# Band of the relative attention read by halves of heads, fewer clears, own values and relative products in other places

## The chip, the cores and the metric

One Trainium2 chip, all 8 of its cores, one launch. The metric is the device time of the slowest core in microseconds (us), as the median of the runs shown; the profile is of one execution, and its span runs from the first to the last instruction of a core.

## What is computed

Four sequences of 512 tokens with 128 features pass through one Macaron block: half of a feed-forward layer, a relative attention, half of the same feed-forward layer again, each behind a layer norm and added to the input.

```
...
    logits = xt @ gate_w.T
    scores = jax.nn.softmax(logits, axis=-1)
    topk_w, topk_i = jax.lax.top_k(scores, K)
    comb = jnp.zeros((T, E), x.dtype).at[jnp.arange(T)[:, None], topk_i].add(topk_w)
    for e in range(E):
        y = y + comb[:, e:e + 1] * _swiglu(xt, w1[e], w2[e], w3[e])
    return y + _swiglu(x, sw1, sw2, sw3)
...
    logits = jnp.einsum('bhqd,bhkd->bhqk', q, k) * scale
    pos = _rel_pos_logits(q_pos, rel_emb).reshape(b, H, n, n)
    probs = jax.nn.softmax(logits + pos, axis=-1)
    out = jnp.einsum('bhqk,bhkd->bhqd', probs, v)
...
x = x + 0.5 * _L0_ffn_ref(_layernorm(x, axis=-1), ...)
x = x + _L0_attn_ref(_layernorm(x, axis=-1), ...)
x = x + 0.5 * _L0_ffn_ref(_layernorm(x, axis=-1), ...)
```

There are 8 experts (2 of them weighted per token, the others with weight 0) with 352 hidden rows each, a shared expert with 192, and 16 heads of 8 features. The learned relative embedding covers distances up to 99; logits beyond it get -1e8. For each query and head there are 199 products with the embedding, one per distance; added to the logits of the keys they lie along a diagonal band, shifted by one key from each query to the next.

## The kernel before

**Tiling.** Each core owns 256 tokens of one sequence (two tiles of 128 queries) and computes the first half-layer for a halo of 100 further keys too. The two cores of a sequence mirror each other. The band also needs q at other tokens ("afar": two tiles), whose relative products each core computes for itself. So there are three jobs of the feed-forward layer: job 0 of 356 columns (the two afar tiles and the halo), job 1 of the 256 own tokens, job 2 of the own tokens after the attention. Weights are split in a high and a low part, and three products make one.

**Rounds.** A job has 24 units of up to 128 hidden rows, one per round. Round i has on TensorE (PE) six up products (lines 1051, 1052, 1055), on ScalarE the activation (877), on VectorE the product g (744), on POOL the weighting with the expert's share (`weigh`, 599), and on TensorE two down products (1093) of the unit five rounds before. Jobs 0 and 1 run through as rounds 0 to 47 and five more.

**The order is written out by hand.** `all_steps` lists the whole program as steps, with `put` hanging a step on a round; each engine walks the list and issues its own share of it. An instruction that waits holds all that stand behind it on its engine. SP (SyncE) has a list of its own: the input loads, `shares(0)`, `shares(1)`, the writes of the relative products, the reads of the band, `shares(2)`, the output.

**Shares.** The gates of job 0 end in a table `comb`. In round `ROWS_AT[0]` (5) TensorE turns it (`rows`, 1069) and ScalarE copies it (`comb_rows`, 895). `shares(0)` on SP waits for this copy, writes it to DRAM (527) and reads it back broadcast to all partitions (537) for experts 4 to 7, used from round 17 on. Experts 0 to 3 get their shares from TensorE instead (`spread`, 1075); the first three in round 5.

**Relative products.** After job 0 the tiles are normalised (POOL `rsqrt` 586, VectorE `scale` 672, round 31 and 32), turned (`turned 0`, 1109, round 34), projected to q (`proj afar`, 1118), spread by one-hot picks to one head in each group of partitions (`pick afar`, 1127 and 1128), and multiplied with the relative embedding in 16 pieces (1144), which ScalarE and VectorE copy to `rl`. SP writes `rl` to DRAM in rows that each start one element later than a plain layout (548, 8 DMAs, the DRAM array `rel_rows`), and reads it back (559, 4 DMAs for each tile of queries, 32 queries by 16 heads by up to 227 keys each) into `band`, so that the rows lie along the diagonal. The cells of `band` that no read covers must hold -1e8: POOL clears the whole of it in 12 memsets (`clear`, 615), after the weights, which used that memory, have been split.

**Heads.** Behind job 1 come the own tokens' norm, turns, projections of k and q, nine warm-up products that read nothing new (`warm`, 1015), the picks of k and q, and then the heads in groups of four: dots (1165), scores (VectorE 794, which adds the band and takes the maximum; the first of each tile of queries waits for all four reads of that tile), `low` (subtracting the maximum: VectorE 802 for even heads, POOL 620 for odd ones), turns (TensorE 1178), exp (ScalarE 968), and the products with the values (1197). The own values (`("v", 1)`: TensorE 1135, VectorE 780) stand between the dots and the turns of the first group. Turn 1 waits until the last user of its PSUM bank has left it, which is this step. The attention ends with an addition to x (VectorE 817).

Of the kernel before, what the change touches and what calls it, by code (L numbers as in the profile page):

```python
# [12 lines left out]
P = 128  # L13
# [4 lines left out]
H, HD = 16, 8  # L18
# [65 lines left out]
ROWS_AT = [5, 22, 5]  # L84
# [12 lines left out]
WIN_AT = [KEYS[qt][0] - (qt * P - HALO) for qt in range(QT)]  # L97
KEY_TILES = [(KEYS[qt][0] + KEYS[qt][1] + P - 1) // P for qt in range(QT)]
# [6 lines left out]
CLEAR_PARTS = 8  # L105
CLEAR_LATE = 4
BAND_END = BAND_AT[-1]
CLEAR_AT = [(2 * WUP * i // CLEAR_PARTS, 2 * WUP * (i + 1) // CLEAR_PARTS) for i in range(CLEAR_PARTS)]
CLEAR_AT += [(2 * WUP + (BAND_END - 2 * WUP) * i // CLEAR_LATE, 2 * WUP + (BAND_END - 2 * WUP) * (i + 1) // CLEAR_LATE) for i in range(CLEAR_LATE)]

# [77 lines left out]
def head_steps():  # L188
# [6 lines left out]
    for g in range(GROUPS + 2):  # L195
        if g < GROUPS:
            n = ROWS_OF_HEADS * g
            steps += [("dot", n + i) for i in range(ROWS_OF_HEADS if g != 1 else 2)]
            steps += [("score", n), ("score", n + 1), ("low", n), ("low", n + 1), ("score", n + 2), ("score", n + 3), ("low", n + 2),
                      ("low", n + 3)]  # L200
            steps += {0: [("v", 1), ("warm", 8, COOL_BANK)], 1: [("fill", 1)], 2: [("xb",)]}.get(g, [])
        for half in range(2):
            steps += aside.get((g, half), [])
            if 0 < g <= GROUPS:
                n = ROWS_OF_HEADS * (g - 1) + 2 * half
                steps += [("turn", n), ("exp", n), ("turn", n + 1), ("exp", n + 1)]
                if g == 1 and half == 0:
                    steps += [("dot", ROWS_OF_HEADS + 2), ("dot", ROWS_OF_HEADS + 3)]
            if g > 1:
                steps.append(("pv", g - 2, half))  # L210
        if g > 1:
            steps += [("keep", *part) for part in KEEPS if part[0] * NJ + part[2] - 1 == g - 2]
        steps += aside.get((g, 2), [])
# [16 lines left out]
def all_steps():  # L230
# [6 lines left out]
    def put(*at):  # L237
        for i, kind in at:
            rounds[i].append(kind)
# [5 lines left out]
        *[(13 + 2 * i, ("pick_of", i)) for i in range(NJ + 1)], (30, ("pad",)), (30, ("fill", 0)))  # L245
    spread_out([("clear", i) for i in range(CLEAR_PARTS)], rounds, 20, 20 + 13)
    spread_out([("clear", CLEAR_PARTS + i) for i in range(CLEAR_LATE)], rounds, 34, 34 + 2 * CLEAR_LATE)

# [3 lines left out]
        (end + 2, ("scale", 2)), (end + 5, ("turned", 0)), (end + 6, ("proj", "afar")),  # L252
        (end + 8, ("pick", "afar", 0)), (end + 8, ("pick", "afar", 1)))
    put(*[(end + 9 + m // 2, ("piece", m)) for m in range(2 * PAIRS)])
# [8 lines left out]
    steps += [("warm", 12, DOT_BANK), ("scale", 3), ("scale", 4), ("turned", 1), ("warm", 4, DOT_BANK), ("proj", "k"), ("proj", "q"), ("warm", 9, DOT_BANK)]  # L263
# [61 lines left out]
def build_program(nc):  # L325
# [14 lines left out]
    with ExitStack() as ctx:  # L340
# [80 lines left out]
        s_rw = [[sem(f"s_rw{qt}_{j}") for j in range(NJ)] for qt in range(QT)]; s_sk = [sem(f"s_sk{qt}") for qt in range(QT)]  # L421
# [86 lines left out]
        def _(sp):  # L508
# [32 lines left out]
            sp.wait_ge(s_pad, 2)  # L541
            for qt in range(QT):
                for j in range(NJ):
                    for copied in s_rl:
                        sp.wait_ge(copied, qt * NJ + j + 1)
                    c0, c1 = (GROUP if j else 0) + j * 4 * HP, GROUP + (j + 1) * 4 * HP
                    dst = bass.AP(scratch.tensor, scratch.offset + qt * QS + c0, [[ROW + 1, P], [1, c1 - c0]])
                    sp.dma_start(dst, rl[:, c0:c1]).then_inc(s_rw[qt][j], 16)
            sp.wait_ge(s_neg, len(CLEAR_AT))
            for qt in range(QT):  # L550
                for written in s_rw[qt]:
                    sp.wait_ge(written, 16)
                for a in range(P // GROUP):
                    c0 = max(GROUP * a, WIN_AT[qt])
                    width = GROUP * a + QW - c0
                    src = bass.AP(scratch.tensor, scratch.offset + qt * QS + GROUP * a * (ROW + 1) + GROUP - 1 + c0 - GROUP * a,
                                  [[ROW, GROUP], [HP, H], [1, width]])
                    dst = skew[qt][GROUP * a:GROUP * (a + 1), :, c0 - WIN_AT[qt]:c0 - WIN_AT[qt] + width]
                    sp.dma_start(dst, src).then_inc(s_sk[qt], 16)  # L559
# [7 lines left out]
        def _(pool):  # L567
# [41 lines left out]
            def clear(i):  # L609

                if i == 0:

                    for done in s_wlo:
                        pool.wait_ge(done, len(PARTS))
                nc.gpsimd.memset(band[:, CLEAR_AT[i][0]:CLEAR_AT[i][1]], NEG).then_inc(s_neg, 1)

# [29 lines left out]
        def _(dve):  # L646
# [138 lines left out]
            def score(n):  # L785
                qt, h = divmod(n, H)
                k0, count = KEYS[qt]
                if h == 0:
                    dve.wait_ge(s_sk[qt], 16 * (P // GROUP))
                    dve.wait_ge(s_fill, FILLS[qt])  # L790
# [500 lines left out]
```

## Time and profile before

| | |
|---|---|
| median of 3 runs | 173.29 us (173.1 to 173.99) |
| the profiled execution, on the device | 172.56 us |
| its span on the slowest core (core 2) | 170.7 us |
| spans of the eight cores | 161.9 to 170.7 us |
| busy on core 2: PE, DVE, ACT, POOL | 159.6, 96.8, 83.5, 86.0 us |
| share of the chain of waits on core 2: PE, DMA, DVE | 70%, 12%, 8% |

PE is TensorE's matmuls, PEld its weight loads, DVE is VectorE, ACT is ScalarE, POOL is GpSimd, SPq is the queue of DMAs that SP issues. Busy PE includes warm-up products and products at a reduced clock, so a busy engine is not one at its peak. A row of the timeline gives the start in us, how long the group of instructions took, the engine, its line, the operation with the names it writes and reads, the count, and in brackets how long the engine was idle before and what released it.

### The profile page before, as it was taken

What the parts mean: (1) busy time and instruction counts of PE and PEld (TensorE: products, weight loads), DVE (VectorE), ACT (ScalarE), POOL (GpSimd) and SP (SyncE); (2) the same over time, 40 slices, a digit from 0 to 9 for tenths busy, and PEclk for the clock granted to TensorE, in tenths of its full rate; (3) what the DMA queues carried; (4) which work ended last, traced back from release to release, by engine and by line L of the source; (5) the groups of instructions that cost most, each with busy time, mean ns of one, the idle gap of its engine ahead of it and who ended that gap; (6) DMA issues with size and microseconds to landing.
All of it is one profiled execution on the core that took longest, in us unless ns stands there. A gap on an engine that the chain in (4) does not pass through costs nothing.

```text
span 170.7 us, 3298 instructions; the slowest of 8 cores (161.9 to 170.7 us)
## 1 busy us (share of the span) xinstructions
PE 159.6 (94%) x1086; PEld 132.7 (78%) x1086; DVE 96.8 (57%) x286; ACT 83.5 (49%) x202; POOL 86.0 (50%) x123
## 2 busy tenths in 40 slices
PE   6888599999999999999999898999999889999992
PEld 6676488888888798999987775555776788999980
DVE  1569725759999676365634359456672356233321
ACT  3364446587762344667624324434656445453430
POOL 3433468969789489774432015323330104748550
PEclk9999789999999999999999997556999999999998
DMA  4799994500002800049999999200000000400001
GB/s 125 152 278 319 325 320 152 128 8 0 4 2 46 201 0 0 4 161 262 228 174 215 197 203 203 51 0 0 4 2 4 0 0 2 127 0 0 6 2 31
DMA packets 10641, 16.79 MB, mean 98 GB/s; under 512 B 712, under 2 KB 7808, under 8 KB 10496
## 3 DMA queue, kind: packets, MB, share of 16 engines
q1 hardware_dynamic: 10480, 16.47, 40.2%
q8 instruction: 9, 0.15, 0.4%
q10 hardware_dynamic: 144, 0.11, 0.2%
q14 instruction: 8, 0.07, 0.1%
HBM read 12.60 MB, written 3.98 MB: 97 GB/s over the span
## 4 chain that ended last, share of the span: by engine, by line
PE 70%; DMA 12%; DVE 8%; ACT 3%; issue 2%; SPq 2%; POOL 2%; DVEq 0%; POOLq 0%; ACTq 0%
PE bank L1093 18%; PE bank L1051 10%; PE bank L1052 9%; PE bank L1055 9%; PE bank L1178 8%; DMA band<-rel_rows 8%; PE bank L1197 5%; DMA band<-w_in 4%; DVE g L744 2%; PE bank L1165 2%; PE bank L1144 1%; POOL g L599 1%; PE bank L1075 1%; SPq L559 1%; ACT w_hi L851 1%
## 5 line engine op out<-in xcount | busy, mean ns | idle before, releaser
L599 POOL TENSOR_TENSOR g<-g,weight 128x256 f32<-128x256 f32 (+1 forms) x66 | 53.7, 830 | 29.8 <-DVE g L744 21.3
L1051 PE MATMUL bank<-xhi,w_hi 128*128 128x256 f32 (+1 forms) x144 | 54.6, 379 | 1.3 <-ACT xhi L856 0.7
L744 DVE TENSOR_TENSOR g<-th,bank 128x256 f32<-128x256 f32 (+1 forms) x66 | 29.3, 457 | 33.8 <-ACT th L877 32.6
L877 ACT ACTIVATE th<-bank 128x256 f32<-128x256 f32 (+1 forms) x72 | 29.6, 411 | 38.1 <-PE bank L1055 36.2
L1093 PE MATMUL bank<-g,w 128*128 128x256 f32 (+1 forms) x144 | 47.1, 415 | 0.1
L1055 PE MATMUL bank<-xlo,w_hi 128*128 128x256 f32 (+1 forms) x144 | 43.0, 299 | 0.0
L1052 PE MATMUL bank<-xhi,w_lo 128*128 128x256 f32 (+1 forms) x144 | 42.9, 298 | 0.0
L1051 PEld LDWEIGHTS bank<-xhi,w_hi 128*128 128x128 f32 x144 | 27.1, 188 | 6.4 <-DVE g L744 1.7
L1052 PEld LDWEIGHTS bank<-xhi,w_lo 128*128 128x128 f32 x144 | 27.2, 189 | 3.2 <-issue 0.4
L1055 PEld LDWEIGHTS bank<-xlo,w_hi 128*128 128x128 f32 x144 | 27.1, 188 | 0.3 <-DVE xlo L678 0.3
L1093 PEld LDWEIGHTS bank<-g,w 128*128 128x128 f32 x144 | 23.0, 191 | 1.6 <-issue 0.6
L968 ACT ACTIVATE g<-bank 128x256 f32<-128x256 f32 (+1 forms) x32 | 13.1, 436 | 15.7 <-PE bank L1178 15.3
L586 POOL TENSOR_TENSOR rstd<-ve,mhalf 128x1 f32<-128x1 f32 (+2 forms) x7 | 4.7, 671 | 16.8 <-DVE ve L663 16.8
L581 POOL TENSOR_TENSOR w_lo<-band,w_hi 128x384 fp32r<-128x384 f32 (+4 forms) x9 | 8.1, 909 | 9.0 <-ACT w_hi L851 9.0
L1015 PE MATMUL bank<-small 128*128 128x128 f32 x82 | 11.3, 274 | 0.0
L851 ACT CAST w_hi<-band 128x384 fp32r<-128x384 f32 (+4 forms) x18 | 8.0, 468 | 6.2 <-DMA band<-w_in 6.1
L794 DVE CUSTOM_DVE_ANT_0 weight<-bank,band 128x328 f32<-128x328 f32 x16 | 7.3, 495 | 5.4 <-PE bank L1165 5.4
L620 POOL TENSOR_SCALAR sc<-sc,smax 128x228 f32<-128x228 f32 x8 | 3.8, 472 | 12.8 <-DVE smax L794 12.8
L620 POOL TENSOR_SCALAR weight<-weight,smax 128x328 f32<-128x328 f32 x8 | 4.9, 610 | 10.6 <-DVE smax L794 10.6
L1197 PE MATMUL bank<-g,v 128*32 128x128 f32 (+1 forms) x160 | 9.9, 325 | 0.0
L1015 PEld LDWEIGHTS bank<-small 128*128 128x128 f32 x82 | 9.3, 141 | 0.7 <-issue 0.5
L672 DVE TENSOR_SCALAR xn<-x,mv,rstd 128x128 f32<-128x128 f32 x12 | 7.3, 642 | 3.2 <-POOL rstd L586 3.2
(110 smaller groups left out, 212.6 us busy)
## 6 DMA issues: line engine op xcount, KB each, us to landing
rel_rows<-rl SPq DMA_DIRECT2D x6, 462.0 KB, 7.0
band<-rel_rows SPq DMA_DIRECT2D x4, 462.0 KB, 12.2
band<-w_in SPq DMA_DIRECT2D x4, 384.0 KB, 10.0
weight<-shares SPq DMA_DIRECT2D x3, 512.0 KB, 5.6
sc<-pick_in SPq DMA_DIRECT2D x1, 1024.0 KB, 17.6
rel_rows<-rl SPq DMA_DIRECT2D x2, 478.0 KB, 5.4
w<-w_in SPq DMA_DIRECT2D x2, 384.0 KB, 10.3
weight<-shares SPq DMA_DIRECT2D x1, 712.0 KB, 7.1
```

Source lines behind the costliest of these rows:

```text
L599: nc.gpsimd.tensor_tensor(gc[0:m, at, 0:w], g[0:m, n % G_RING, 0:w], weight[0:m, UNITS[u][0][0], 0:w], ALU.mult).then_inc(s_gc, 1)
L744: nc.vector.tensor_tensor(to, th[0:m, n % TH_RING, 0:w], h3, ALU.mult).then_inc(s_g, 1)
L851: nc.scalar.copy((w1_hi, w3_hi)[n][:, c], whole).then_inc(s_whi[n], 1)
L877: nc.scalar.activation(th[0:m, n % TH_RING, 0:w], bank[0:m, b1, c1:c1 + w], ACT.Silu).then_inc(s_th, 1)
L968: nc.scalar.activation(pT[:, n % PT_RING, 0:w], bank[:, TURN_BANK + n % 2, 0:w], ACT.Exp, scale=-1.0).then_inc(s_pT, 1)
L1015: nc.tensor.transpose(bank[:, b, 0:P], ident, ident)
L1051: mm(out, hi_w[:, cols], hi_x, start=True, stop=False)
L1052: mm(out, lo_w[:, cols], hi_x, start=False, stop=False)
L1055: ins = mm(out, hi_w[:, cols], lo_x, start=False, stop=True)
L1093: mm(bank[:, Y_BANK, 0:w], w2[0:m, u, :], hidden, start=(u == 0), stop=(u == NU - 1)).then_inc(s_y, 1)
L1178: ins = nc.tensor.transpose(bank[:, TURN_BANK + n % 2, i * P:(i + 1) * P], sc[qt][:, score_slot(n), i * P:(i + 1) * P], ident)
L1197: ins = mm(bank[VW * row:VW * (row + 1), O_BANK[part], j * P:(j + 1) * P], v[0:m, kt, n % H, :], pT[0:m, n % PT_RING, kt * P:(kt + 1) * P] ...
```

## The change

Five edits in one:

1. `ROWS_AT[0]` goes from 5 to 9: turning and copying job 0's shares, and with it `shares(0)` on SP, come four rounds later.
2. The 12 clears of the whole band give way to 6 of only the columns that no read covers (`OPEN`: 8 heads by 96 or 97 columns each), in rounds 16 to 26. `pad` and `fill` move ahead of them, from round 30 to 28 and 27.
3. Each read of the band becomes two, for heads 0 to 7 and 8 to 15, with a semaphore for each half of a tile; the first score of each half waits for that half. Order of the queue: all writes, then tile 0's first half, its second, tile 1's first half, its second.
4. `("v", 1)` moves from between dots and turns of the first group to ahead of the picks; four warm-up products behind it take the place of nine.
5. `turned 0`, `proj afar`, `pick afar` and the pieces move one round ahead.

```
-ROWS_AT = [5, 22, 5]
+ROWS_AT = [9, 22, 5]
...
+OPEN = [(qt, h, c0, c1) for qt in range(QT) for c0, c1 in ((0, (P - GROUP if WIN_AT[qt] == 0 else 0)), (QW - WIN_AT[qt], KEYS[qt][1]))
+        if c1 > c0 for h in (0, H // 2)]
...
-            steps += {0: [("v", 1), ("warm", 8, COOL_BANK)], 1: [("fill", 1)], 2: [("xb",)]}.get(g, [])
+            steps += {0: [("warm", 8, COOL_BANK)], 1: [("fill", 1)], 2: [("xb",)]}.get(g, [])
...
-        *[(13 + 2 * i, ("pick_of", i)) for i in range(NJ + 1)], (30, ("pad",)), (30, ("fill", 0)))
-    spread_out([("clear", i) for i in range(CLEAR_PARTS)], rounds, 20, 20 + 13)
-    spread_out([("clear", CLEAR_PARTS + i) for i in range(CLEAR_LATE)], rounds, 34, 34 + 2 * CLEAR_LATE)
+        *[(13 + 2 * i, ("pick_of", i)) for i in range(NJ + 1)], (28, ("pad",)), (27, ("fill", 0)))
+    put(*[(16 + 2 * i, ("clear", i)) for i in range(len(OPEN))])
...
-        (end + 2, ("scale", 2)), (end + 5, ("turned", 0)), (end + 6, ("proj", "afar")),
-        (end + 8, ("pick", "afar", 0)), (end + 8, ("pick", "afar", 1)))
-    put(*[(end + 9 + m // 2, ("piece", m)) for m in range(2 * PAIRS)])
+        (end + 2, ("scale", 2)), (end + 4, ("turned", 0)), (end + 5, ("proj", "afar")),
+        (end + 7, ("pick", "afar", 0)), (end + 7, ("pick", "afar", 1)))
+    put(*[(end + 8 + m // 2, ("piece", m)) for m in range(2 * PAIRS)])
...
-    steps += [("warm", 12, DOT_BANK), ("scale", 3), ("scale", 4), ("turned", 1), ("warm", 4, DOT_BANK), ("proj", "k"), ("proj", "q"), ("warm", 9, DOT_BANK)]
+    steps += [("warm", 12, DOT_BANK), ("scale", 3), ("scale", 4), ("turned", 1), ("warm", 4, DOT_BANK), ("proj", "k"), ("proj", "q"), ("v", 1), ("warm", 4, DOT_BANK)]
...
+            def read(qt):
+                for part in range(SK_HALVES):
+                    h0, h1 = part * H // SK_HALVES, (part + 1) * H // SK_HALVES
+                    for written in s_rw[qt][part * NJ // SK_HALVES:(part + 1) * NJ // SK_HALVES]:
+                        sp.wait_ge(written, 16)
+                    for a in range(P // GROUP):
+                        c0 = max(GROUP * a, WIN_AT[qt])
+                        width = GROUP * a + QW - c0
+                        src = bass.AP(scratch.tensor, scratch.offset + qt * QS + GROUP * a * (ROW + 1) + GROUP - 1 + c0 - GROUP * a + h0 * HP,
+                                      [[ROW, GROUP], [HP, h1 - h0], [1, width]])
+                        dst = skew[qt][GROUP * a:GROUP * (a + 1), h0:h1, c0 - WIN_AT[qt]:c0 - WIN_AT[qt] + width]
+                        sp.dma_start(dst, src).then_inc(s_sk[qt][part], 16)
...
-                nc.gpsimd.memset(band[:, CLEAR_AT[i][0]:CLEAR_AT[i][1]], NEG).then_inc(s_neg, 1)
+                qt, h, c0, c1 = OPEN[i]
+                nc.gpsimd.memset(skew[qt][:, h:h + H // 2, c0:c1], NEG).then_inc(s_neg, 1)
...
+                if h % (H // SK_HALVES) == 0:
+                    dve.wait_ge(s_sk[qt][h // (H // SK_HALVES)], 16 * (P // GROUP))
                 if h == 0:
-                    dve.wait_ge(s_sk[qt], 16 * (P // GROUP))
                     dve.wait_ge(s_fill, FILLS[qt])
```

Line numbers of the changed kernel are 3 to 7 higher than before. On POOL around the norm of the afar tiles (`rstd` of three tiles; L599 and L604 are the weightings), before:

```order
L599 TENSOR_TENSOR g<-g,weight 128x256
L615 MEMSET band 128x752
L599 TENSOR_TENSOR g<-g,weight 128x256
L615 MEMSET band 128x752
L586 TENSOR_TENSOR rstd<-ve,mhalf 128x3
L599 TENSOR_TENSOR g<-g,weight 128x256 x3
L615 MEMSET band 128x720
L599 TENSOR_TENSOR g<-g,weight 128x256 x2
L615 MEMSET band 128x720
```

and after:

```order
L580 MEMSET sc0 128x8x28
L611 MEMSET rl 128x32
L612 MEMSET rl 128x16x32
L604 TENSOR_TENSOR g<-g,weight 128x256 x3
L591 TENSOR_TENSOR rstd<-ve,mhalf 128x3
L604 TENSOR_TENSOR g<-g,weight 128x256 x19
L591 TENSOR_TENSOR rstd<-ve,mhalf 128x1 x2
```

No clear is left among the weightings there. On TensorE in rounds 33 and 34 (the transposes are those of `small,xn`; up products read `xhi` and `xlo`, down products `g,w2`), before:

```order
L1093 MATMUL bank<-g,w2 128x256
L1051 MATMUL bank<-xhi,w1_hi 128x256
L1052 MATMUL bank<-xhi,w1_lo 128x256
L1055 MATMUL bank<-xlo,w1_hi 128x256
L1051 MATMUL bank<-xhi,w3_hi 128x256
L1052 MATMUL bank<-xhi,w3_lo 128x256
L1055 MATMUL bank<-xlo,w3_hi 128x256
L1093 MATMUL bank<-g,w2 128x256
L1109 MATMUL bank<-small,xn 128x128 x3
L1051 MATMUL bank<-xhi,w1_hi 128x256
```

and after:

```order
L1100 MATMUL bank<-g,w2 128x256
L1116 MATMUL bank<-small,xn 128x128 x3
L1058 MATMUL bank<-xhi,w1_hi 128x256
L1059 MATMUL bank<-xhi,w1_lo 128x256
L1062 MATMUL bank<-xlo,w1_hi 128x256
L1058 MATMUL bank<-xhi,w3_hi 128x256
L1059 MATMUL bank<-xhi,w3_lo 128x256
L1062 MATMUL bank<-xlo,w3_hi 128x256
L1100 MATMUL bank<-g,w2 128x256
L1125 MATMUL bank<-xnT_afar,wide 128x256
```

The transposes stand ahead of round 34's products instead of behind them. On VectorE at the start of the heads (the rows that take a band are scores, `lo` is the end of the projections), before:

```order
L761 SCALAR_TENSOR_TENSOR lo<-bank,bks,hi 128x256
L761 SCALAR_TENSOR_TENSOR lo<-bank,small,hi 128x256
L767 TENSOR_SCALAR k<-bank 128x2x256 x2
L794 ISA sc0,smax<-bank,band 128x228
...
L802 TENSOR_SCALAR sc0<-sc0,smax 128x228
L780 TENSOR_TENSOR v<-bank,wide 128x32x8
L794 ISA sc0,smax<-bank,band 128x228
```

and after:

```order
L767 SCALAR_TENSOR_TENSOR lo<-bank,bks,hi 128x256
L767 SCALAR_TENSOR_TENSOR lo<-bank,small,hi 128x256
L786 TENSOR_TENSOR v<-bank,wide 128x32x8
L773 TENSOR_SCALAR k<-bank 128x2x256 x2
L801 ISA sc0,smax<-bank,band 128x228
```

The addition of the values comes ahead of the picks of k instead of behind the first four scores.

## Rows read from the trace of the kernel before

**Rows 1.** The list of cores: span, mean granted clock of TensorE.
```profile
core 2: 170.7 us, clock 0.947
...
core 5: 162.0 us, clock 1.000
```

**Rows 2.** Timeline of core 2: the first score (start, duration, engine, line, operation).
```profile
101.10 0.40 DVE L794 CUSTOM_DVE_ANT_0 sc<-bank,band 128x228 f32<-128x228 f32 x1 [1.31 <-DMA band<-rel_rows]
```

**Rows 3.** Timeline of core 5, the start of the heads.
```profile
96.91 0.38 PE L1165 MATMUL bank<-k,q 32*128 32x228 f32 x4
...
97.22 0.71 PE L1135 MATMUL bank<-wide,xnT_keys 128*128 128x128 f32 x4
97.46 0.40 DVE L794 CUSTOM_DVE_ANT_0 sc<-bank,band 128x228 f32<-128x228 f32 x1 [0.23 <-PE bank L1165]
...
99.23 0.42 DVE L780 TENSOR_TENSOR v<-bank,wide 128x256 f32<-128x256 f32 x1
...
99.70 0.44 PE L1178 MATMUL bank<-small,sc 128*128 128x128 f32 x2 [0.23 <-DVE v L780]
```

**Rows 4.** Line 817, the additions that end the attention: core 2, then core 5.
```profile
L817 DVE TENSOR_TENSOR x<-bank,xb x2: 284/288/292, 126.5 to 134.3; 128x128 f32<-128x128 f32 x2
...
L817 DVE TENSOR_TENSOR x<-bank,xb x2: 282/287/292, 117.8 to 125.6; 128x128 f32<-128x128 f32 x2
```

**Rows 5.** Windows, core 2 twice, then core 5: us; PE, PEld, DVE, ACT, POOL; clock, DMA, GB/s.
```profile
100.00:105.00 5.00, 4.00 (x28) 2.78 (x27) 3.90 (x21) 1.45 (x5) 1.49 (x4) 0.98 1.14 203
105.00:118.00 13.00, 13.00 (x94) 7.70 (x91) 7.14 (x36) 4.93 (x14) 4.60 (x10) 0.50 0.23 42
...
105.00:118.00 13.00, 13.00 (x155) 8.67 (x155) 10.80 (x48) 7.44 (x19) 5.33 (x10) 1.00 0.01 2
```

**Rows 6.** Timeline of core 2: the first dots.
```profile
99.47 0.38 PE L1165 MATMUL bank<-k,q 32*128 32x228 f32 x4
```

**Rows 7.** Timeline of core 2: rows and spread products of round 5.
```profile
18.56 0.27 PE L1069 MATMUL bank<-small,spread 128*24 128x128 f32 x1 [1.57 <-DVE spread L726]
...
19.18 0.62 PE L1075 MATMUL bank<-small,spread 128*128 128x128 f32 x3 [0.34 <-ACT comb_rows L895]
```

**Rows 8.** Timeline of core 2, SP's queue: issues of the share table and the band.
```profile
19.15 1.12 SPq L527 DMA_DIRECT2D shares<-comb_rows  x3
28.05 0.40 SPq L537 DMA_DIRECT2D weight<-shares  x1
...
85.28 13.43 SPq L559 DMA_DIRECT2D band<-rel_rows  x8
```

**Rows 9.** The chain of waits of core 2: down products of rounds 9 and 17.
```profile
28.61 0.60 PE bank L1093 x2
...
41.82 0.60 PE bank L1093 x2
```

**Rows 10.** DMA issues of core 2: count, KB each, us from issue to landing.
```profile
band<-rel_rows SPq DMA_DIRECT2D x4, 462.0 KB, 12.2
...
weight<-shares SPq DMA_DIRECT2D x1, 712.0 KB, 7.1
...
band<-rel_rows SPq DMA_DIRECT2D x1, 262.0 KB, 9.1
```

**Rows 11.** Timeline of core 2, rounds 33 and 34.
```profile
63.41 2.12 POOL L599 TENSOR_TENSOR g<-g,weight 128x256 f32<-128x256 f32 x3
63.55 2.70 DVE L672 TENSOR_SCALAR xn<-x,mv,rstd 128x128 f32<-128x128 f32 x3 [0.16 <-POOL rstd L586]
63.62 0.47 PE L1051 MATMUL bank<-xhi,w_hi 128*128 128x256 f32 x1
...
64.76 0.47 PE L1051 MATMUL bank<-xhi,w_hi 128*128 128x256 f32 x1
...
65.47 0.70 POOL L615 MEMSET band<- 128x720 f32 x1
...
66.40 0.52 PE L1109 MATMUL bank<-small,xn 128*128 128x128 f32 x3
```

More of the change, by code:

```diff
@@ L103 @@
 FILLS = [sum((k0 > 0) + (k0 + count < KEY_TILES[qt] * P) for qt, (k0, count) in enumerate(KEYS[:n + 1])) for n in range(QT)]
[L105 to L109, printed above, removed]
+SK_HALVES = 2
 VW = 32
@@ L420, in build_program @@
         s_r, s_rl = sem("s_r"), [sem("s_rl_scalar"), sem("s_rl_vector")]
-        s_rw = [[sem(f"s_rw{qt}_{j}") for j in range(NJ)] for qt in range(QT)]; s_sk = [sem(f"s_sk{qt}") for qt in range(QT)]
+        s_rw = [[sem(f"s_rw{qt}_{j}") for j in range(NJ)] for qt in range(QT)]; s_sk = [[sem(f"s_sk{qt}_{part}") for part in range(SK_HALVES)] for qt in range(QT)]
         s_s, s_sc, s_t, s_pT, s_pv = (sem(f"s_{n}") for n in ("s", "sc", "t", "pT", "pv"))
@@ L540, in _, with write @@
             shares(1)
-            sp.wait_ge(s_pad, 2)
-            for qt in range(QT):
+            def write(qt):
                 for j in range(NJ):
@@ L548, in _ @@
                     sp.dma_start(dst, rl[:, c0:c1]).then_inc(s_rw[qt][j], 16)
-            sp.wait_ge(s_neg, len(CLEAR_AT))
-            for qt in range(QT):
[L551 to L559, printed above, removed]
+            def read(qt):
[10 more added lines that the diff above has]
+                        sp.dma_start(dst, src).then_inc(s_sk[qt][part], 16)
+            sp.wait_ge(s_pad, 2)
+            for qt in range(QT):
+                write(qt)
+            sp.wait_ge(s_neg, len(OPEN))
+            for qt in range(QT):
+                read(qt)
             shares(2)
```

## The prediction

> **What bounds the kernel now.** I begin with the list of cores. The slowest sets the time, and core 2 takes 170.7 us where core 5 takes 162.0, at mean granted clocks of 0.947 and 1.000 [rows 1]. The work is the same on every core, so the 8.7 us between them are waits and clock, and I look for where they arise. The first score of the attention starts at 101.10 on core 2 and at 97.46 on core 5 [rows 2, 3]; the last addition of the attention starts at 134.3 and 125.6 [rows 4]. From score to addition that is 33.2 and 28.14 us: 5.06 of the 8.7 are lost inside the heads, 3.6 ahead of them. The table of windows shows the loss inside: from 105 to 118 core 2 has a granted clock of 0.50 (1.2 of 2.4 GHz) and issues 94 matmuls, core 5 has 1.00 and 155 [rows 5]. Ahead of the fall, from 100 to 105, TensorE of core 2 is busy 4.00 of 5.00 us, the only thin spot there. The reader is to see that the thin spot has a cause: the dots of core 2 were issued at 99.47 [rows 6], and VectorE stood 1.31 us until the band landed [rows 2]; TensorE, behind four scores, had nothing but warm-up products. Core 5 had its dots at 96.91 and its score 0.55 later, at once [rows 3]. So the landing of the band on the slowest core costs its wait, and in its wake the clock.
>
> **The sum goes against the profiled execution**: span 170.7, and 172.56 on the device, so 1.86 around it; the median of the runs, 173.29, lies 0.7 above that.
>
> **Rows and their shares four rounds later.** The three first spread products start at 19.18, released by ScalarE's copy of comb_rows; the rows products that this copy needs started at 18.56 [rows 7]. With rows gone from round 5 the spread products can start at 18.56: -0.62. In round 9 the rows products and the copy come back, 0.27 us of TensorE, which nothing then waits for at once: +0.1. I take -0.5 (ends 0 and -0.62). What pays is the share table: SP wrote it at 19.15 and issued its read at 28.05 [rows 8], because the write stood behind the input loads. Round 9 is at 28.61 and round 17, which first needs a share of that table, at 41.82 [rows 9]. After the change the write is issued at some 28.9. If it takes 2, the read is issued at 31 and lands 7.1 later [rows 10], at 38: free. If it takes 8.9 again, 45: TensorE waits 3. The loads are nearly through by then, so I take 0.
>
> **Clears.** Twelve memsets go and six smaller ones come, four of the twelve out of the rounds around the normalisation. POOL is not on the path where they stood; nothing for itself. The six stand in rounds 16 to 26, where a round lasts 13.21 / 8 = 1.65 [rows 9] and a weighing of 356 columns, by those of 256 (2.12 for three), some 1.0; of two rounds 1.3 is free, and a clear took 0.70 [rows 11]. Ends 0 and +0.5; I take 0.
>
> **Relative products a round sooner.** TensorE would reach the three transposes at 64.76, a round before their present 66.40 [rows 11]. But the third normalised tile ends at 63.55 + 2.70 = 66.25, 0.15 ahead of them. Those three instructions took 2.70; the third ended with the clear (65.47 to 66.17), the first two while POOL weighed. With the clear gone I let the third end as close behind the third weighing, which ends at 63.41 + 2.12 = 65.53: 65.61, transposes from 65.76 to 66.28. Round 34 has still to follow, 1.14 as the round from 63.62 to 64.76: it ends at 67.3, or 67.2 if it starts while the transposes drain. Before, round 34 and the transposes were through at 66.40 + 0.52 = 66.92. So +0.4. The ends: -0.5 if the tile is done by 64.76 (64.76 + 0.52 + 1.14 = 66.42), +1.14 if it still ends at 66.25. In exchange the pieces, their writes and the reads of the band are issued some 0.7 sooner, if SP's queue is not itself the limit.
> By the Trainium skill, "SBUF — State Buffer", section "Who interferes with whom", certain two-port VectorE instructions and GpSimd instructions exclude each other, the second waiting out the whole first. By that rule the next weighing, which takes the clear's place, could hold the tile too, and the sum would be up to 0.74 worse. The rows agree in so far as the third tile ended right behind a POOL instruction, and not in so far as the first two ended beside running weighings.
>
> **Band by halves of heads.** The reads are still issued behind all writes, now 16 of half the size, in the order tile 0 heads 0-7, heads 8-15, tile 1 the same. The first score needs 716 x 32 x 8 x 4 bytes = 0.73 MB in place of 1.47. At the 203 GB/s that the queue moved from 100 to 105 [rows 5] that is 3.6 us. Tile 0 took from 85.28 [rows 8] to 101.1; half of it, in proportion, is there at 93.2, and at 97.5 if later halves take half of the rest. Either is ahead of the dots. Then the score starts 0.55 behind the dots, as on core 5. The dots stand at 99.47 less 0.1 (terms above, -0.5 and +0.4): 99.92 in place of 101.10, **-1.2**. The waits added at heads 8 of each tile stop VectorE with its scores, and TensorE's turns behind them; but these heads come some 4 to 5 us behind the first, and the whole of tile 0 lands by 101: free.
>
> **Values in front of the picks.** On TensorE the four value products and four warm-up ones now stand where nine warm-up ones stood, so they cost nothing there. Between the first dots and turn 0 the value products go (0.71), and turn 1 no longer waits for VectorE's addition of the values (0.23) [rows 3]: together -0.94. VectorE now does this addition (0.42) in front of the k picks, where it delays picks, dots and score by at most that: -0.52 left. VectorE idles there in part for TensorE; I take **-0.55** (ends 0 and -0.94).
>
> **Clock.** With the score at once behind the dots, and turn 1 without a wait, core 2 looks as core 5 does there, which kept 1.00. I take the fall in the heads as gone: **-5.05**, the difference of [rows 4] less that of [rows 2, 3].
>
> Sum: 170.7 - 1.2 - 0.55 - 5.05 = 163.9; with 1.86, 165.8; half a microsecond more for the median: **166.3**. Of the 7 us five are clock, that is, a consequence which no instruction carries.
>
> **Rivals.**
> 1. The clock still falls in the heads of some core. Every core must be spared, and eight are drawn. Half as long a fall leaves 2.5: 168.8; the whole leaves 5.05: 171.3. For it: the thin stretch also has four scores between dots and turns, which stay. Against: core 5 had them without a fall. Chance 0.32.
> 2. Slower: the price of a read is its issue, not its bytes. SP took 13.43 us for eight, 1.68 each [rows 8]. At that price sixteen take 26.9, the first half of tile 1 is issued 13.4 behind, and scores wait at every half, some 8 us together less the rest of the gains: 174, and 179 with the fall; I say 176. It decides from about 1.2 us for an issue of half size. Against it: landing grows with size, 262 KB in 9.1 and 462 KB in 12.2 [rows 10], and the moved rate was steady, so the queue's issue looks held back by bytes. Chance 0.06. In the Trainium skill, "DMA: Bandwidth & Descriptors", section "Rules for kernel authors", small transfers are to be coalesced, with at least 1 MiB in one for full bandwidth. By this the halving would lose rate; here 203 GB/s came with pieces of 0.26 to 0.46 MB.
> 3. The third tile ends no sooner, as a weighing takes the clear's place. TensorE then stands 1.5 us at 64.8, and the clock falls there: 1.14 in place of 0.4 for the stand, +1.7 for a short fall (a third of the 5.05): 168.7. Chance 0.07.
> 4. The change doesn't do what it says: halves land together, as all sixteen share the same engines, so wait and fall stay, and only rows and values pay: 171.6 to 172.5. Chance 0.05.
>
> **How the numbers follow.** The forecast has 0.50. Its own range is 163.8 to 168: below, the ends of the terms (0.4 for the values, 0.9 for the tile, 0.5 for the median) give 164.5, and a part of the 3.6 us by which core 2 is behind core 5 ahead of the heads may go as well; above, +0.75 for the tile and a wait of the share table in part. The whole range goes up to 171.0, which takes in rival 3 and most of rival 1; a full fall, and rivals 2 and 4, are left out. A measurement of this kernel can tell some 0.5% from no change, 172.4 to 174.2. Faster: the forecast, rivals 1 and 3 nearly whole, a part of 4: 0.85. Within: the rest of 4 and a forecast that a late share table or tile eats up, 0.08. Slower: rival 2, and a little for its like, 0.07.
>
> **What the profile would show.** Right: first scores 0.5 to 0.6 behind the dots on every core, no wait for the band above 0.3 at any half; turn 1 without a wait for VectorE's values; granted clock near 1.00 between 100 and 120 everywhere; last addition some 28 us behind the first score on the slowest core; first spread products straight behind round 5's up products. Wrong: a half that is waited for by a microsecond or more at heads 8 or in tile 1 (rival 2); transposes of the normalised tiles that stand over a microsecond for VectorE (rival 3); a granted clock of 0.50 in the heads with no band wait ahead of it (rival 1), which would say that the wait was not the cause of the fall; an 8 us write of the share table, with round 17 late.

## The result, and the profile after

The changed kernel takes 166.1 us (median of 4 runs, 166.08 to 166.88); the kernel before, in 4 runs beside it, 173.19 (171.02 to 173.99). The ratio is 0.9665, with a 95% interval of 0.9554 to 0.9775: faster by 3.3%, and by 4.1% in the medians; the forecast was 166.3. The profiled execution took 166.08, with a span of 164.1 on its slowest core. The ratios here leave disturbed runs out; as the clock falls studied here also differ from run to run, medians of all runs stand beside them.

The list of cores of the changed kernel (span, mean granted clock), three of the eight:

```profile
core 0: 162.0 us, clock 1.000
core 1: 164.1 us, clock 0.975
...
core 4: 160.9 us, clock 0.999
```

The cores lie within 3.2 us where they lay within 8.8, and the slowest is another one [rows 1]. The start of the heads on core 0, from the timeline:

```profile
97.23 0.38 PE L1172 MATMUL bank<-k,q 32*128 32x228 f32 x4
...
97.78 0.40 DVE L801 CUSTOM_DVE_ANT_0 sc<-bank,band 128x228 f32<-128x228 f32 x1 [0.23 <-PE bank L1172]
...
98.90 0.73 PE L1185 MATMUL bank<-small,sc 128*128 128x128 f32 x4
```

The score follows the dots by 0.55, where core 2 of before stood for the band [rows 2, 6], and four turn products go in one run, where turn 1 stood for VectorE [rows 3]. On all eight cores dots and first score lie 0.55 or 0.56 apart. Line 824, the end of the attention, on cores 0 and 2:

```profile
L824 DVE TENSOR_TENSOR x<-bank,xb x2: 282/287/292, 117.8 to 125.5; 128x128 f32<-128x128 f32 x2
...
L824 DVE TENSOR_TENSOR x<-bank,xb x2: 286/290/293, 117.9 to 125.7; 128x128 f32<-128x128 f32 x2
```

From 97.78 to 125.5 are 27.7 us; the eight cores take 27.75 to 27.77, where before they took 28.1 to 33.2 [rows 4]. The windows of core 2, with the columns of [rows 5]:

```profile
100.00:105.00 5.00, 4.96 (x52) 3.03 (x50) 4.24 (x26) 2.77 (x9) 3.21 (x9) 1.00 1.13 213
105.00:118.00 13.00, 13.00 (x151) 8.62 (x154) 10.80 (x49) 7.37 (x20) 5.32 (x10) 1.00 0.15 30
```

From 105 to 118 there are 151 matmuls at a clock of 1.00, where there were 94 at 0.50. No core shows a fall in the heads. Apart from the last 2 us of a span, what is left is one early fall, as falls ahead of 25 us are called here, on core 1:

```profile
8.00:18.00 10.00, 9.76 (x43) 9.29 (x43) 7.12 (x19) 5.53 (x14) 2.95 (x3) 0.66 1.00 294
```

SP's queue on core 0, to be held against [rows 8], and the landing of the smaller issues, against [rows 10]:

```profile
26.10 1.01 SPq L524 DMA_DIRECT2D shares<-comb_rows  x3
28.06 0.40 SPq L534 DMA_DIRECT2D weight<-shares  x1
...
81.81 14.51 SPq L557 DMA_DIRECT2D band<-rel_rows  x16
```

```profile
band<-rel_rows SPq DMA_DIRECT2D x8, 231.0 KB, 9.3
...
weight<-shares SPq DMA_DIRECT2D x1, 712.0 KB, 4.2
```

On this core sixteen reads took 14.51 to issue, 0.91 each; over the eight cores it was 0.86 to 1.06, against 1.43 to 1.68 for one of twice the size before. But two stands (stops of an engine that waits) are new, shown on core 0. In the first, round 16, POOL waits for VectorE with the weighings behind it, and TensorE for a weighing; in the second, TensorE stands ahead of the transposes of round 33:

```profile
37.30 0.76 POOL L621 MEMSET band<- 128x776 f32 x1 [1.53 <-DVE w_lo L829]
...
39.02 0.86 PE L1100 MATMUL bank<-g,w 128*128 128x356 f32 x2 [0.32 <-POOL g L604]
...
60.69 2.80 POOL L604 TENSOR_TENSOR g<-g,weight 128x256 f32<-128x256 f32 x4
60.82 2.06 DVE L678 TENSOR_SCALAR xn<-x,mv,rstd 128x128 f32<-128x128 f32 x3 [0.15 <-POOL rstd L591]
...
61.80 0.59 PE L1100 MATMUL bank<-g,w 128*128 128x256 f32 x2
...
63.02 0.52 PE L1116 MATMUL bank<-small,xn 128*128 128x128 f32 x3 [0.64 <-DVE xn L678]
```

### The profile page after: what moved, and what is told of

It reads as the page before. It is cut to its first block, busy times and chain, and to the rows that moved or that the text cites. A ratio compares the mean times of both kernels' runs of the same rounds, so it can differ in the third digit from the quotient of the medians.

```text
span 164.1 us, 3290 instructions; the slowest of 8 cores (160.9 to 164.1 us)
## 1 busy us (share of the span) xinstructions
PE 154.4 (94%) x1081; PEld 131.2 (80%) x1081; DVE 93.1 (57%) x286; ACT 83.0 (51%) x202; POOL 83.4 (51%) x117
## 4 chain that ended last, share of the span: by engine, by line
PE 71%; DVE 10%; POOL 7%; issue 5%; DMA 2%; ACT 2%; DVEq 0%; POOLq 0%; ACTq 0%
PE bank L1100 17%; PE bank L1058 9%; PE bank L1059 9%; PE bank L1062 9%; PE bank L1185 7%; PE bank L1204 4%; POOL g L604 4%; DMA x<-x_in 2%; PE bank L1022 2%; PE bank L1172 2%; DVE xn L678 2%; DVE g L750 2%; PE bank L1151 2%; POOL rstd L591 2%; PE bank L1134 1%
## 5 line engine op out<-in xcount | busy, mean ns | idle before, releaser
L604 POOL TENSOR_TENSOR g<-g,weight 128x256 f32<-128x256 f32 (+1 forms) x66 | 54.7, 849 | 26.9 <-DVE g L750 21.9
L1100 PE MATMUL bank<-g,w 128*128 128x256 f32 (+1 forms) x144 | 46.5, 411 | 0.4 <-POOL g L604 0.3
L1059 PE MATMUL bank<-xhi,w_lo 128*128 128x256 f32 (+1 forms) x144 | 43.6, 303 | 0.0
L1058 PEld LDWEIGHTS bank<-xhi,w_hi 128*128 128x128 f32 x144 | 27.8, 193 | 4.6 <-issue 1.1
L1059 PEld LDWEIGHTS bank<-xhi,w_lo 128*128 128x128 f32 x144 | 27.8, 193 | 3.1 <-issue 0.2
L1062 PEld LDWEIGHTS bank<-xlo,w_hi 128*128 128x128 f32 x144 | 27.7, 192 | 0.1
L975 ACT ACTIVATE g<-bank 128x256 f32<-128x256 f32 (+1 forms) x32 | 12.3, 435 | 10.0 <-PE bank L1185 10.0
L1022 PEld LDWEIGHTS bank<-small 128*128 128x128 f32 x77 | 8.7, 141 | 0.7 <-issue 0.5
L1204 PE MATMUL bank<-g,v 128*32 128x128 f32 (+1 forms) x160 | 8.5, 282 | 0.0
L921 ACT COPY weight<-weight 32x256 f32<-32x256 f32 (+1 forms) x18 | 7.8, 431 | 1.2 <-POOL g L604 0.7
```

Of the source, the lines that this page charges most:

```text
L604: nc.gpsimd.tensor_tensor(gc[0:m, at, 0:w], g[0:m, n % G_RING, 0:w], weight[0:m, UNITS[u][0][0], 0:w], ALU.mult).then_inc(s_gc, 1)
L975: nc.scalar.activation(pT[:, n % PT_RING, 0:w], bank[:, TURN_BANK + n % 2, 0:w], ACT.Exp, scale=-1.0).then_inc(s_pT, 1)
L1022: nc.tensor.transpose(bank[:, b, 0:P], ident, ident)
L1058: mm(out, hi_w[:, cols], hi_x, start=True, stop=False)
L1059: mm(out, lo_w[:, cols], hi_x, start=False, stop=False)
L1062: ins = mm(out, hi_w[:, cols], lo_x, start=False, stop=True)
```

## The experiments

Three theories on the fall in the heads went into the first two experiments, A (the wait for the band starts it), B (the values between dots and turns do) and C (it comes from outside). The runs came in three sets, 1 to 4, 5 to 7, and 8, each with the kernel before beside it. Its time differs from set to set (medians of 171.01, 171.44 and 171.11, and 173.19 beside the change), but the median over all its core spans hardly does (164.6, 164.85 and 164.6), so across sets that median is compared and not the time; the change has 162.4. Two distances are used besides, both read on the timeline of each core: from the first spread products (round 5) to the transposes of `turned 0`, and from there to the first dots.

Before they were 45.59 or 45.60 on four cores, 47.2 on the three with an early fall of the clock and on core 6, which has none (experiment 6 shows what held it), and 33.06; after 45.45 to 45.83, and 34.20. The 45.45 (core 1; 45.49 on core 4) is that of cores which nothing else held: on the other six the first weighings held TensorE right behind the first spread products, by 0.16 to 0.38 in all.

**1. Only the halves.** The kernel before, with edit 3.

```
...
-                    sp.dma_start(dst, src).then_inc(s_sk[qt], 16)
+                        sp.dma_start(dst, src).then_inc(s_sk[qt][part], 16)
...
-                    dve.wait_ge(s_sk[qt], 16 * (P // GROUP))
+                    dve.wait_ge(s_sk[qt][h // (H // 2)], 16 * (P // GROUP))
```

> The kernel before with only the reads of the band halved (edit 3). Theory A, that the wait for the band costs its own time and starts the fall of the clock in the heads: the first score follows the dots by 0.55 us on every core, no granted clock of 0.50 between 100 and 120 us, from first score to last addition 28.1 to 28.4 us on every core (core 5 of before had 28.14); 166 to 168 us. Theory B, that the value products and VectorE's addition of the values between dots and turns start the fall: the wait for the band is gone, but some core still has 0.50 in the heads and takes 30 to 33 us for them; 169 to 172 us. Theory C, that the fall comes from outside the kernel: falls as often as before, 170 to 173 us.

Measured: 166.95 us (median of 6; before 171.01 in 23 runs), ratio 0.981 (0.975 to 0.9871). In the profile the score follows the dots by 0.55 on all cores, no clock falls in the heads, and they take 28.11 to 28.13 us. A holds. Three cores have an early fall near 20 us, as in the profile before, and with it 163.7 to 165.7 us.

**2. Only the values.** The kernel before, with edit 4 (both lines of the change's diff on `("v", 1)`).

> The kernel before with only the own values moved in front of the picks (edit 4). Theory A: waits of 0.6 to 1.6 us for the band stay on the slow cores and their clock still falls; where none falls, the heads take 27.7 us in place of 28.14; 170.5 to 173 us. Theory B: the waits stay but no clock falls in the heads, 27.7 us from first score to addition everywhere; 166 to 168 us.

Measured: 171.45 us (median of 13), ratio 1.0109 (1.0001 to 1.0218): no gain in the time. Core 7, the slowest, its first score and its clock:

```profile
97.81 0.38 PE L1165 MATMUL bank<-k,q 32*128 32x228 f32 x4
99.19 0.40 DVE L794 CUSTOM_DVE_ANT_0 sc<-bank,band 128x228 f32<-128x228 f32 x1 [1.06 <-DMA band<-rel_rows]
```

```profile
105.00:118.00 13.00, 13.00 (x105) 7.49 (x103) 6.59 (x30) 5.71 (x15) 3.95 (x7) 0.56 0.15 27
```

VectorE waits 1.06 us for the band and the clock is at half for most of the next 13 us, though turn 1 waits for no values. Three of eight cores fall in the heads. On those that don't and that have the band in time the heads take 27.8. B falls; the edit is worth its 0.37 us only where the band is there.

**3. Everything but the halves.** The changed kernel with `SK_HALVES = 1`.

> The changed kernel with each tile's band read in one piece again (edit 3 undone, all else kept). Theory A: the first score waits on cores whose second half landed behind it (up to 2.8 us on core 2 in the profile of the change), and such a core falls to 0.50 in the heads; 168 to 171 us. Theory B: the same waits, at most 2.8 us, without a fall in the heads; 166.5 to 168.5 us. If the other edits alone had made the band early, no wait at all: 166.1 us.

Measured: 168.64 us (median of 12; single runs from 165.23 to 171.86), ratio 0.9771 (0.9699 to 0.9843). In the profile the scores of cores 0 and 6 wait for the band, and these two fall; core 0:

```profile
96.28 0.38 PE L1172 MATMUL bank<-k,q 32*128 32x228 f32 x4
97.58 0.40 DVE L801 CUSTOM_DVE_ANT_0 sc<-bank,band 128x228 f32<-128x228 f32 x1 [0.98 <-DMA band<-rel_rows]
```

```profile
105.00:118.00 13.00, 13.00 (x113) 7.91 (x114) 8.10 (x36) 6.27 (x15) 3.87 (x7) 0.64 0.01 2
```

The other six don't wait at their first score and don't fall in the heads; with the values alone (experiment 2) seven of eight waited, so edits 1, 2 and 5 together, which make the band come sooner against the dots, spare most cores, but not all, and one of eight is enough. Cores 1, 3, 4 and 7 wait for the band at the first score of the second tile of queries, 0.64 to 0.97 where 0.50 is the wait for its dots, and keep their clock. A once more.

**4. Relative products in their old rounds.** The changed kernel without edit 5.

```
-        (end + 2, ("scale", 2)), (end + 4, ("turned", 0)), (end + 5, ("proj", "afar")),
+        (end + 2, ("scale", 2)), (end + 5, ("turned", 0)), (end + 6, ("proj", "afar")),
...
```

> The changed kernel with the relative products back in their old rounds (edit 5 undone). My theory: TensorE no longer stands 1.0 us ahead of the transposes, for the third tile is done at the same time but is wanted a round later; the first dots come 0.8 to 0.9 us sooner after the first spread products, the first half still lands ahead of them; 165.2 us (0.5% under the change). Rival: the pieces, and with them the band, come later against the dots by 1.1 us, the first score waits 0.3 to 1 us on the cores where DMA is slow, and a clock falls: 166 to 168 us.

Measured: 164.55 us (median of 6, 163.87 to 165.06), ratio 0.9669 (0.9617 to 0.9721). By its ratio it can't be told from the change (0.9665); the median over its core spans is 161.4, 1.0 less, and the distances decide. On core 0 the tiles take the same 2.06, and TensorE now has round 34 in front of them:

```profile
16.93 0.51 PE L1082 MATMUL bank<-small,spread 128*128 128x128 f32 x3 [0.96 <-DVE spread L732]
...
60.17 2.06 DVE L678 TENSOR_SCALAR xn<-x,mv,rstd 128x128 f32<-128x128 f32 x3 [0.16 <-POOL rstd L591]
...
61.14 0.59 PE L1100 MATMUL bank<-g,w 128*128 128x256 f32 x2
...
62.29 0.59 PE L1100 MATMUL bank<-g,w 128*128 128x256 f32 x2
...
62.72 0.49 PE L1116 MATMUL bank<-small,xn 128*128 128x128 f32 x3
```

With the move, on core 1 of the change:

```profile
19.60 0.51 PE L1082 MATMUL bank<-small,spread 128*128 128x128 f32 x3 [0.51 <-DVE spread L732]
...
65.05 0.52 PE L1116 MATMUL bank<-small,xn 128*128 128x128 f32 x3 [0.64 <-DVE xn L678]
```

From spread to transposes it is 45.79 (45.78 to 45.81 on the five cores that no weighing held there), against 45.45 with the move; from transposes to dots 33.03 in place of 34.20. So edit 5 brought the transposes forward by 0.34 and put a whole round, 1.17 us, behind them: 0.8 us lost, as my theory has it. The band was in time without it on every core.

**5. Rows in round 5 again.** The kernel of experiment 4 with `ROWS_AT = [5, 22, 5]`.

> The changed kernel with edits 5 and 1 undone (relative products in their old rounds, rows again in round 5); to be held against the run with edit 5 alone undone, 164.55 us. Theory: the first spread products again start 0.6 us behind the rows products, 0.1 comes back in round 9, so 0.5 more: 165.1 us. On top of it TensorE stands longer near 18 us, and the early fall of the clock near 20 us, seen in the profiles of all three kernels with rows in round 5, comes back on some core with up to 1.6 us: 165 to 166.7 us. Rival: rows in round 9 gain nothing, as the weighings set the pace there: 164.5 us and no early fall.

Measured: 165.52 us (median of 6), ratio 0.9824 (0.9754 to 0.9893). The spread products start 0.62 behind the rows again, and from there to the transposes it is 45.70 in place of 45.79: 0.5, as put. The median over all 48 core spans of the six runs is 162.0, against 161.4 in experiment 4: 0.6. Two cores of the profile have the early fall; in experiment 4 none. In the profiles of the kernels with rows in round 5 (before, 1, 2 and 5) 11 of 32 cores fall near 20 us, with rows in round 9 (after, 3, 4, 6 and 7) 3 of 40. These kernels differ in other edits too, and over all runs of this pair 12 of 48 core spans have a mean clock of 0.991 or less with rows in round 5 and 8 of 48 with rows in round 9. That edit 1 makes early falls rarer is thus likely, but not shown.

**6. The old clears.** The kernel before with edits 1, 3 and 4.

> The kernel before with edits 1, 3 and 4, so with the twelve clears of the whole band and the relative products in their old rounds; it differs from the run with edit 5 undone (164.55 us) by the clears alone. Theory: the new clears pay nothing; their first one, in round 16, waits on POOL for VectorE's last low weights with the weighings queued behind it, and costs TensorE 0.4 to 0.6 us in round 18. So this kernel has no stand there and from first spread to transposes 45.2 to 45.6 us in place of 45.8: 164.1 to 164.5 us. Rival: POOL's four late clears beside the weighings hold VectorE's tiles and TensorE, and taking them away is worth more than that stand: 165 us or more.

Measured: 165.43 us (median of 6), ratio 0.982 (0.9753 to 0.9887); median over the 40 core spans of five runs, without one of 182.46 us, 162.05. Neither side is right alone. Four cores go from spread to transposes in 45.5 to 45.7, close to what the theory has; the other four in 46.4 to 46.9. Core 3, one of those:

```profile
56.42 0.73 POOL L601 TENSOR_TENSOR g<-g,weight 128x256 f32<-128x256 f32 x1 [3.46 <-DMA weight<-shares]
...
58.53 0.73 POOL L617 MEMSET band<- 128x752 f32 x1
...
59.22 0.72 POOL L601 TENSOR_TENSOR g<-g,weight 128x256 f32<-128x256 f32 x1
59.26 1.37 DVE L665 TENSOR_SCALAR ve<-mv 128x3 f32<-128x3 f32 x1
59.88 0.72 POOL L617 MEMSET band<- 128x752 f32 x1
```

A small VectorE instruction of 128x3, which takes 0.17 on core 4, took 1.37 on VectorE: it ended at 60.63, right behind a weighing and a clear. The reciprocal root on POOL, the tiles and the transposes come that much later. The four held cores, by 0.7 to 1.2 us, are those on which POOL had waited 3.46 to 4.33 for a late read of job 1's shares, so that weighings and clears were still in its queue when VectorE was done; the other four waited 2.17 or not at all. On core 5 the small instruction took only 0.20, and the root stood behind a weighing and a clear on POOL itself. Without late clears such a wait (up to 3.40, core 4 of experiment 8) held nothing. Core 6 of before, with 4.70, was held the same way, for 1.6. The other four lose less: experiment 7 will show 45.19 with six clears that nothing waits for, so the twelve cost 0.3 to 0.5 there.

**7. The six clears in rounds 20 to 25.** The kernel of experiment 4, with one clear in each of these rounds.

```
-    put(*[(16 + 2 * i, ("clear", i)) for i in range(len(OPEN))])
+    put(*[(20 + i, ("clear", i)) for i in range(len(OPEN))])
```

> The changed kernel with edit 5 undone and its six clears in rounds 20 to 25 in place of 16 to 26. Theory: no wait on POOL for VectorE's last low weights, no stand of TensorE in round 18; from first spread to transposes 45.2 to 45.4 us in place of 45.8: 164.0 to 164.2 us. Rival: six clears in six rounds in a row put 0.76 us more into rounds of 1.3 to 1.6 us, with weighings of 0.95, and the stand only moves: 164.5 us.

Measured: 45.19 to 45.20 from spread to transposes on six cores, 0.6 less than in experiment 4, and no wait of TensorE on core 0 from 30 to 62 us. The median over all 48 core spans is 160.85, 0.55 less. The time, 164.66 us (median of 6; ratio 0.9767, 0.971 to 0.9824), shows nothing of that: in the profile core 4 has an early fall and 163.1 us, 1.7 more than the next. The mechanism is as expected, the time isn't: the slowest core took the gain.

**8. Warm-up products in the stand of round 5.** Experiment 7 with six products of the identity, whose result nobody reads, ahead of the first spread products.

```
+            if k == 0 and i == SPREAD_AT[0][0]:
+                steps.append(("warm", 6, COOL_BANK))
```

> The run with late clears, and six warm-up products ahead of the first spread products in round 5, where TensorE stands 0.8 to 1.5 us for VectorE's shares. The extra products compute nothing that is used. Theory: that stand starts the early fall of the clock near 20 us, which one core in eight still showed; filled with some 0.8 us of products it goes, no core shows 0.50 between 18 and 24 us, the slowest core comes down to the others: median 163.5 to 163.9 us in place of 164.66. Rival: the fall near 20 us has another cause (the thin stretch before, from 8 us on): as many cores fall, 164.6 us; or the products come to stand ahead of shares that are there already and cost up to 0.5 us: 165 us.

Measured: 163.76 us (median of 6, 163.2 to 165.33), ratio 0.977 (0.9721 to 0.982) to the runs of before in its own set (median 171.11). The median over the cores stays at 160.75; of 48 core spans 2 have a mean clock of 0.991 or less, against 8 in experiment 7. That fits the theory that the stand was where most early falls began, but the counts are small and the sets differ, so it is not settled; on core 0 the products also fill only a part of the stand, of which 0.80 is left. Core 3 of the profile is at half clock already at 14 us, ahead of that place. By the median over the cores this version is the fastest of the study, 160.75 against 162.4 of the change; its ratio to before, 0.977, doesn't show that.

## Why the prediction held, step by step

The time came out 0.2 us from the forecast, and the large term is shown; that the rest agrees so closely is in part luck. The first of the new clears cost 0.6 that the sum put at nothing. And the sum kept what core 2 of before had lost ahead of the heads, an early fall between spread products and transposes (47.22 where others have 45.59); only its range allowed for less. Core 2 had none this time, but another core had one: core 1 falls ahead of the spread products, which start at 19.60 where the other seven have them at 16.46 to 18.23, and needs 45.45 behind them. Without it the slowest core would have been core 5, 163.0, so 1.1 us less. In all four runs the slowest core has a mean clock of 0.99 or less.

- **Clock, -5.05: right, by the mechanism given.** Over ten profiles, 11 cores had their first score at least 0.39 us later than the 0.55 behind the dots, and 8 of them fell to 0.50 in the heads; of the 69 others none did. Experiments 1 and 3 take the wait away and bring it back by edit 3 alone. All runs together agree: a mean clock of 0.97 or less, as a long fall leaves it, stands at 25 of 104 core spans in experiment 2 and 12 of 96 in experiment 3, and at none of 272 in the change and experiments 1, 4, 5, 7 and 8 (experiment 6 has two, both in its run of 182.46 us). The prediction looked at the first score alone; the second tile's reads come late too. On core 6 of before the fall begins only behind the first score of that tile:

```profile
110.72 0.50 DVE L794 CUSTOM_DVE_ANT_0 weight<-bank,band 128x328 f32<-128x328 f32 x1 [1.86 <-DMA band<-rel_rows]
...
114.00:120.50 6.50, 6.50 (x49) 4.36 (x49) 3.74 (x16) 3.25 (x7) 2.44 (x4) 0.50 0.01 3
```

Core 4 waited there for 1.87 and kept its clock; its heads took 29.5, 1.4 more than on core 5. With the halves no core waits for the band at either tile.
- **First score, -1.2.** The step, score 0.55 behind the dots, is right on all cores. Its time was to be 99.92 on core 2; it is 97.91, since core 2 had no early fall this time, and 99.81 on core 1, which had one.
- **Values, -0.55.** With the halves alone the heads take 28.11 to 28.13, with edit 4 besides 27.75 to 27.77: -0.37. The mechanism is right, its two sizes were not: the -0.94 had counted the products and turn 1's wait as if both lay on the path in full, and the 0.42 set against it cost nothing (33.06 from transposes to dots in experiment 2 too).
- **Rows, -0.5.** Measured -0.5 on the distances (experiment 5 against 4). Its cover held: on core 0 the write of the share table, issued at 26.10, let the read be issued 2.0 us later and not 8.9, and the read landed in 4.2. The prediction did not consider that with this edit early falls may become rarer (11 of 32 cores against 3 of 40): rows in round 5 put a second stand of 0.3 us behind the first.
- **Clears, 0.** This step failed by its place: it counted POOL's time in rounds 16 to 26 and not what the first clear waits for. It waits for VectorE's last low weights, 1.53 us, with the weighings queued behind it: +0.6 (experiment 7 against 4). "Nothing for itself" for the late clears was wrong too: besides the third tile, which the next step counts, they held four cores of experiment 6 for 0.7 to 1.2, where POOL was already late.
- **Relative products, +0.4.** As it was put, the move and the tile's release from the clear in one, this step came out about right. From the first spread products to the first dots it is 78.65 on core 5 of before and 79.66 on core 1 after; of the 1.0 between them 0.6 is the first clear's and 0.1 the rows', which leaves +0.3. The reading of the tiles was right: they took 2.06, and the third ended 0.08 behind a weighing, as on the trace of before it ended 0.08 behind the clear [rows 11]. But that gain is edit 2's, and I set it against the cost of edit 5. Judged alone, as in experiment 4, the move costs 0.8: the transposes come only 0.34 sooner, since they wait for the tile, and a round of 1.17 stands behind them that used to fill the wait. The 0.7 us by which the reads were to be sooner weren't needed.
- **The rivals.** 1 (the clock still falls): not with the halves, in seven profiles of eight cores each. 2 (price per issue): sixteen issues took 0.86 to 1.06 each, under the 1.2 from which it decides. 3: the third tile was free of the clear and took 0.76 in place of 1.41; TensorE stood 0.64 ahead of the transposes on every core, and no clock fell there. 4: no half was waited for.

By the rule of the Trainium skill, "SBUF — State Buffer", section "Who interferes with whom", VectorE's two-port instructions and GpSimd's exclude each other. The traces agree: every one of the three tiles ended 0.08 or 0.09 behind a POOL instruction, and took 0.66 to 0.78 beside weighings. In the prediction I read the first two as ending beside running weighings; they ended right behind one, just after the next had begun. In one point the measurement goes further: the third tile of before, and the addition shown in experiment 6, waited out two instructions, a weighing and then a clear.

## What to carry to other kernels

A short wait on the path may cost several times its length if the clock falls behind it (on core 0 of experiment 3 the score came 0.75 us late, and the heads took 5.0 us more than without a fall); look at the clock behind each wait, core by core, and price it with a core that did not wait. To move a step forward pays in full only if its input is ready there: ask what the engine did in the old place while it waited, since that work then stands behind the step. With eight cores the time is that of the unluckiest, so a gain on each core may be invisible until the last random loss is gone; the median over the cores tells it.

## What the runs showed of the hardware that was not expected

A read of the band of half the size took some 0.6 of the time to issue: 0.86 to 1.06 us against 1.43 to 1.68, so the queue was held back more by bytes than by the number of issues. A VectorE instruction on 128x3 elements took 1.37 us in place of 0.17 behind two POOL instructions in a row. Of the 11 cores whose first score came at least 0.39 us late, three, with up to 0.7, kept the full clock, and one fell only behind its second tile's wait; what decided there stays open.
